# Tanh with a bias for some tiles at the entry and in the second half of an additive attention, and another order of a second norm

### What is the reference?

```python
def _L0_conv_ref(...):          # neighbourhood attention, 8 heads, 7 x 7 keys
    ...
    y = x + out * gate
    return (y - mu) / jnp.sqrt(var + 1e-05) * ln_g + ln_b

def _L1_attn_ref(inputs, Wt, Wx, bh, Wa, ba):       # per image: 1024 queries, 1024 keys, 32 units
    q = jnp.einsum('bld,du->blu', inputs, Wt)
    k = jnp.einsum('bld,du->blu', inputs, Wx)
    h = jnp.tanh(q[:, :, None, :] + k[:, None, :, :] + bh)
    e = jnp.einsum('biju,u->bij', h, Wa[:, 0]) + ba[0]
    a = jax.nn.softmax(e, axis=-1)
    return jnp.einsum('bij,bjd->bid', a, inputs)

x = _L0_conv_ref(x, ...)
t = _to_tokens(x)
t = t + _L1_attn_ref(_ln_t(t), ...)                 # _ln_t: the second norm, no weights
t = t + _L1_ffn_ref(_ln_t(t), ...)                  # top-1 of 8 experts, capacity 1.25
```

### What was edited?

Units 0 and 4 are made by ScalarE alone, as eight tanh instructions of 512 columns which read the keys and take the query as their bias. So are the last two of eight tiles in units 1 to 3, and the last of four (1024 columns) in units 36 to 63, where VectorE and GpSimd each do 512 columns fewer per unit. The other tiles are summed and get one tanh, as before. The first keys are copied by VectorE, ahead of the last block's head sums. The second norm of blocks 4 to 7 runs in one stretch ahead of the steps: blocks 4 and 5 are weighed by GpSimd one round earlier, block 6 and 7 are done by VectorE together. TensorE turns the first tokens one round earlier, runs 16 short matmuls at step 1, and makes the second keys at step 2 in place of step 1.

```diff
+BIASED = (0, CH // 2)
+HEAVY = range(36, T // 2)
...
-    gate = lambda u: FIRST if u < NEW_KEYS[1] else KEYS_1 if u < NEW_KEYS[2] else project_step(NB - 1) + 9
-    return [u for u in range(T) if max(u - DEPTH + 1, gate(u)) == t]
+    gate = lambda u: KEYS_1 if u < NEW_KEYS[2] else project_step(NB - 1) + 9
+    return [u for u in range(NEW_KEYS[1] + 1, T) if max(u - DEPTH + 1, gate(u)) == t]
+
+def own_tiles(u):
+    return 0 if u in BIASED else 6 if u < NEW_KEYS[1] else 3 if u in HEAVY else 8
...
         def pool_part(u, n):
...
+            if u in HEAVY:
+                return (0, L) if n < 2 else (0, HL)
...
@@ gpsimd
-            scale_rows(2, 4, 7)
-            weigh_rows("lng", ALU.mult, 4, 7)
-            weigh_rows("lnb", ALU.add, 4, 7, done=True)
+            scale_rows(2, 4, 6)
+            weigh_rows("lng", ALU.mult, 4, 6)
+            weigh_rows("lnb", ALU.add, 4, 6, done=True)
...
-                    if lo < hi:
+                    if lo < hi and n < own_tiles(u):
...
-            for t in range(FIRST, END):
+            key_query_sums(1)
+            key_query_sums(2)
+            normal_rows(2, 4, 6)
+            key_query_sums(3)
+            for t in range(KEYS_1, END):
...
-                if t == FIRST + 2:
-                    normal_rows(2, 4, 7)
@@ tensor
+            pe.wait_ge(n_ready, NG * RS)
+            query_columns(0, 1)
             values(RS - 1)
-            query_columns(0, 1)
+            key_half(0, 2)
+            sums(BS - 1)
+            query_key_rows("wqe", 2, 3, q_done)
+            spread(BS - 1)
+            pe.wait_ge(pta_ready, chunks_before(RS) - RS)
+            query_key_rows("wqo", 2, 4, q_done)
+            project(BS - 1)
             pe.wait_ge(ptd_ready, RS)
-            pe.wait_ge(pta_ready, chunks_before(RS) - RS)
-            key_half(0, 5)
-            query_key_rows("wqe", 2, 2, q_done)
-            query_key_rows("wqo", 2, 3, q_done)
-            query_key_rows("wk", 2, 4, k_done)
+            query_key_rows("wk", 2, 5, k_done)
...
-            for t in range(FIRST, END):
+            for t in range(END):
+                if t == 1:
+                    keep_clock(16, 6)
+                if t == KEYS_1 + 1:
+                    pe.wait_ge(q_ready, 6)
+                    turn_tokens(1, 3)
+                    pe.wait_ge(k4_ready, 1)
+                    query_columns(1, 2)
+                    pe.wait_ge(k_ready, 3)
+                    key_half(1, 5)
@@ scalar
-            heads_out(BS - 1)
             act.wait_ge(q4_done, 1)
             nc.scalar.activation(q4[:, 0:P], bank(1, 0, P), ACT.Identity, bias=c_("bh")).then_inc(q4_ready, 1)
-            keys_out(0, 5)
-            query_rows(1, 0, 0, 2)
-            query_rows(1, 0, 1, 3)
-            act.wait_ge(k_done, 3)
-            nc.scalar.activation(kT[:, 0:512], bank(4), ACT.Identity, bias=c_("bk")).then_inc(k_ready, 1)
+            heads_out(BS - 1)
 
             def hidden_units(t):
-                act.wait_ge(pool_sums, t + 1)
-                act.wait_ge(dve_sums, t + 1)
-                nc.scalar.activation(ring[t % DEPTH], ring[t % DEPTH], ACT.Tanh).then_inc(h_ready, 1)
+                tiles, own = tiles_of_unit(t), own_tiles(t)
+                if own < len(tiles):
+                    known = 1 if t < NEW_KEYS[1] else 2
+                    act.wait_ge(k4_ready, known)
+                    act.wait_ge(q4_ready, known)
+                    if t >= DEPTH:
+                        act.wait_ge(h_used, t - DEPTH + 1)
+                    for at, k0, keys, m, _, _ in tiles[own:]:
+                        last = nc.scalar.activation(ring[t % DEPTH][:, at:at + keys], k4[:, k0:k0 + keys], ACT.Tanh,
+                                                    bias=q4[:, m:m + 1])
+                if own:
+                    to = tiles[own][0] if own < len(tiles) else QPG * L
+                    act.wait_ge(pool_sums, pool_summed(t))
+                    if dve_summed(t):
+                        act.wait_ge(dve_sums, dve_summed(t))
+                    last = nc.scalar.activation(ring[t % DEPTH][:, 0:to], ring[t % DEPTH][:, 0:to], ACT.Tanh)
+                last.then_inc(h_ready, 1)
...
+                if t == 0:
+                    query_rows(1, 0, 0, 3)
+                    query_rows(1, 0, 1, 4)
+                    act.wait_ge(k_done, 3)
+                    nc.scalar.activation(kT[:, 0:512], bank(5), ACT.Identity, bias=c_("bk")).then_inc(k_ready, 1)
@@ vector
+            keys_out(0, 2)
+            inverse(BS - 1)
+            dve.wait_ge(ln_rows, 2)
+            dve.wait_ge(y_ready, 7)
+            row_stats(4, 7)
+            scaled(BS - 1)
+            gated(BS - 1)
+            dve.wait_ge(y_ready, BS)
+            row_stats(7, 8)
+            scale_late(0, 4, 8)
+            dve.sem_inc(ln_last, 1)
+            link.end()
+            normal_rows(y_all, 6, 8)
+            weigh_rows(6, 8)
+            row_stats(6, 8)
+            scale_late(0, 6, 8)
+            link.end()
+            normal_rows(x_all, 6, 8)
+            dve.sem_inc(t_ready[1], 1)
...
-                if t == FIRST:
-                    dve.wait_ge(ln_rows, 2)
-                    row_stats(4, 7)
-                    scale(4, 7, lnh[:, 4:7], lnw[:, 4:7])
-                    dve.sem_inc(ln_last, 1)
-                    link.end()
-                if t == FIRST + 3:
-                    dve.wait_ge(y_ready, BS)
-                    row_stats(7, 8)
...
```

### What does the profiler show before the change?

One profiled execution on the slowest core, in us unless ns is written; L12 is line 12 of the kernel. 1 busy time (PEld: TensorE's weight loads), 2 busy tenths in 40 slices (PEclk: granted clock), 3 DMA queues, 4 the chain that ended last, 5 costly groups with the idle time before them and its releaser, 6 DMA issues.

```text
span 712.1 us, 12354 instructions
## 1 busy us (share of the span) xinstructions
PE 548.5 (77%) x4512; PEld 272.0 (38%) x4512; DVE 516.3 (73%) x1442; ACT 571.3 (80%) x364; POOL 506.1 (71%) x588
## 2 busy tenths in 40 slices
PE   6997835999898969798939577676776666758994
PEld 3665621434343434354304122221231222237783
DVE  2677767877989797888865896977878778633456
ACT  3675637899999997999977999999999999920531
POOL 1002167997979778998998998989798798611474
PEclk9999975999999989899988899999999999977998
DMA  8600100100000000000800000000000000001400
GB/s 307 211 2 2 60 1 1 60 1 5 1 12 3 12 0 14 1 9 5 323 0 13 0 12 9 5 12 1 13 9 4 12 10 5 10 3 34 132 25 27
DMA packets 14108, 24.32 MB, mean 34 GB/s; under 512 B 1296, under 2 KB 11058, under 8 KB 13024
## 3 DMA queue, kind: packets, MB, share of 16 engines
q1 hardware_dynamic: 12640, 20.63, 8.5%
q0 software_dynamic: 1408, 2.91, 1.2%
HBM read 16.79 MB, written 7.37 MB: 34 GB/s over the span
## 4 chain that ended last, share of the span: by engine, by line
PE 32%; issue 21%; DVE 21%; ACT 17%; POOL 8%; DMA 1%; DVEq 0%; POOLq 0%; SPq 0%; ACTq 0%
ACT front L1148 15%; PE ps L895 9%; POOL front L581 5%; DVE front L1427 5%; PE ps L693 3%; PE ps L1056 3%; PE ps L1046 3%; PE ps L915 2%; DVE back L1236 2%; PE ps L722 2%; PE ps L741 2%; PE ps L732 1%; DVE back L1263 1%; POOL y_all L540 1%; PE ps L938 1%
## 5 line engine op out<-in xcount | busy, mean ns | idle before, releaser
L1148 ACT ACTIVATE front<-front 128x4096 f32<-128x4096 f32 x128 | 454.9, 3605 | 36.8 <-POOL front L581 24.9
L581 POOL TENSOR_SCALAR front<-k,q 128x1024 f32<-128x1024 f32 (+1 forms) x464 | 413.5, 908 | 42.3 <-PE ps L895 33.5
L895 PE MATMUL ps<-front,cst 128*32 128x512 f32 x2048 | 261.0, 630 | 80.4 <-ACT front L1148 73.5
L1427 DVE TENSOR_SCALAR front<-ps,q 128x512 f32<-128x512 f32 (+1 forms) x256 | 213.8, 878 | 22.0 <-PE ps L895 17.4
L895 PEld LDWEIGHTS ps<-front,cst 128*32 128x32 f32 x2048 | 55.9, 113 | 200.3 <-ACT front L1148 99.8
L1088 ACT ACTIVATE back<-back,mn 128x320 f32<-128x320 f32 (+1 forms) x128 | 62.4, 537 | 14.2 <-DVE mn L1236 14.2
L540 POOL TENSOR_SCALAR y_all<-y_all,mvs,lny 128x128 f32<-128x128 f32 x15 | 11.7, 786 | 74.2 <-DVEq L1392 58.9
L1236 DVE CUSTOM_DVE_ANT_0 back<-ps,back 128x320 f32<-128x320 f32 (+1 forms) x128 | 54.0, 469 | 12.5 <-PE ps L693 10.4
L1459 DVE COPY ptm<-ps 128x512 f32<-128x512 f32 x32 | 22.1, 692 | 38.2 <-PE ps L906 36.7
L693 PE MATMUL ps<-conv 32*128 32x320 f32 (+1 forms) x256 | 38.3, 477 | 4.9 <-DVE mn L1236 4.8
L1263 DVE COPY back<-ps 128x512 f32<-128x512 f32 x44 | 30.2, 686 | 7.5 <-PE ps L732 7.3
(11 more groups left out here) (146 smaller groups left out, 658.9 us busy)
## 6 DMA issues: line engine op xcount, KB each, us to landing
back<-in_w SPq DMA_DIRECT2D x2, 2048.0 KB, 10.8
xbuf<-rec SPq DMA_DIRECT2D x1, 2720.0 KB, 21.3
back<-in_top SPq DMA_DIRECT2D x2, 1024.0 KB, 6.2
back<-in_bottom SPq DMA_DIRECT2D x2, 1024.0 KB, 6.5
front<-xbuf SPq DMA_DIRECT2D x2, 720.0 KB, 7.0
back<-in_inner SPq DMA_DIRECT2D x1, 1280.0 KB, 10.6
back<-in_b SPq DMA_DIRECT2D x1, 1280.0 KB, 16.1
xT<-in_xT SPq DMA_DIRECT2D x4, 256.0 KB, 6.4
```

Of the source, the lines that this page charges most:

```text
L581: last = nc.gpsimd.tensor_scalar(ring[u % DEPTH][:, at + lo:at + hi], k4[:, img * L + k0 + lo:img * L + k0 + hi], q4[:, m:m + 1], 1.0, ALU ...
L895: last = nc.tensor.matmul(bank(to)[c * U:(c + 1) * U, :], c_("wa", U - QPG - QPG * row, 2 * U - QPG - QPG * row), ring[t % DEPTH][:, at:at ...
L1148: nc.scalar.activation(ring[t % DEPTH], ring[t % DEPTH], ACT.Tanh).then_inc(h_ready, 1)
L1427: last = nc.vector.tensor_scalar(ring[u % DEPTH][:, at + lo:at + keys], ps[:, base + k0 + lo:base + k0 + keys], q4[:, m:m + 1], None, ALU.add)
```

### How long did it take before?

| | |
|---|---|
| median of three runs | 715.55 us |
| profiled execution, its own time | 713.9 us |
| its span | 712.1 us |
| busy PE / DVE / ACT / POOL | 548.5 / 516.3 / 571.3 / 506.1 us |
| ACT, tanh of the units (L1148) | 128 of 3605 ns, 454.9 us |
| its idle time behind GpSimd's sums (L581) | 24.9 us |
| POOL, sums of the units (L581) | 464, 413.5 us |
| DVE, sums of the units (L1427) | 256, 213.8 us |

### What did the forecast say?

The prediction took the kernel, where the change acts first, to be bound by the entry into the passage, with ScalarE waiting for sums and keys. 715.5 - 11.6 (entry) - 4 (late units) = 700 us; predicted 700.5, range 694 to 708.

### What happened to the run time?

Change in run time: -3.0%.

The changed kernel takes 695.28 us (median of 4 runs, 691.04 to 695.78) against 715.56: a ratio of 0.9701, with a 95% interval of 0.9653 to 0.9749. In a second comparison it took 691.28 against 715.93, 0.968 (0.965 to 0.971). It is faster by 20 to 25 us.

What follows compares the result with a forecast made beforehand.

Steps and rivals of the forecast that it cites:

- 11.6 for the entry: Entry, up to where ScalarE is saturated: 126.7 - 113.5 (second keys) - 1.6 (unit 4's longer form) = 11.6 us won.
- 4 for the late units: Units 36 to 63: of 14.2 us of ScalarE waits at most 8.6 winnable; 4 counted, TensorE being busy 46.3 of 50.
- unit 0's sums would no longer bind: Start of the entry: units 0 and 4 need no sums, where ScalarE had idled from 95.5 to 105.07 before unit 0.
- Eight biased tanhs of 512 columns: Unit 0 on ScalarE: 0.65 us per biased tanh, 5.2 us for the unit, from 92.2 to 97.4.
- units 1 to 3 as 4.05: ScalarE in the entry: units 1 to 3 take about 4.05 us each, ending at 111.7.
- The first half's keys: Start of the entry: keys of the first half there at about 92 us, as before.
- The second half's keys: Entry, ahead of unit 4: second keys come at about 113.5 us, after block 7's norm and the token turn.
- forecast near 108: Second norm in the entry: block 7's norm chain, without the interleaved unit sums, ends near 108 us.
- the stretch from TensorE's turning of the tokens to the keys: Entry, after block 7's norm: token turn, queries and keys take 5.4 us, as from 117.1 to 122.5 before.
- a second instruction per unit: Units 36 to 63: ScalarE gains a second instruction per unit, about 0.2 us each, 5.6 us in all.
- nothing from 400 to 600 us would absorb the gain: From 400 to 600 us: ScalarE is busy in full, so nothing there absorbs or adds.
- The forecast's case for a slower kernel: Entry: extra ScalarE instructions on a saturated engine, GpSimd's late unit 3 delaying it, nothing won: 722 us; slower 0.05.

### Why the time fell as forecast, and which terms were off

**Main cause.** ScalarE, which sets the pace of the tanh layer, waited less in two places, and the two gains add up. At the entry into the layer (units 0 to 4) the keys of the second half (token blocks 4 to 7) are ready earlier, and units 0 and 4 wait for no sums (ScalarE stood idle 9.52 us ahead of unit 0 and now does so for 1.37); in units 36 to 63 GpSimd keeps up. With the entry's changes alone the kernel took 702.92 us against 716.0, with the late form alone 707.28: 13.1 and 8.7 us, 21.8 together, where the whole change gave 20.3 (695.28 against 715.56) and, timed once more, 24.6. ScalarE has no less to do, it is even busier (578.3 against 571.3 us); its waits for sums fell from 36.8 to 8.5 us.

The forecast added up to 15.6 us, 11.6 for the entry and 4 for the late units, and so put the time at 700 us. Both places were right; both terms were too small, the second by more than half.

**The entry: forecast 11.6, measured 13.1.** The forecast said that unit 0's sums would no longer bind and that ScalarE would wait for the norm of the last block and the keys behind it. In the changed kernel's trace the two chains end together: the second half's keys are there 0.1 us before ScalarE is free for unit 4, so neither is the limit alone. Where TensorE was slower, ScalarE did wait for these keys (0.84 us with the entry's changes alone). From the last copy of the first stage to the first softmax of the layer it takes 53.29 us instead of 67.83. By the traces the 14.5 us are 4.6 from a norm that starts earlier (GpSimd weighs two blocks one round sooner and VectorE does the rest), 5.75 from its steps, 1.5 from the stretch to the keys, and 2.7 from unit 4 made without sums. Two of these were put to a test. With unit 4 summed again, from keys to unit 5 it took 8.54 us instead of 5.82, and ScalarE waited 4.95 for GpSimd. With the norm back in its old order it started 4.2 us later. What the 5.75 are made of is argued and not parted by a run: no unit sums between the steps, one chain of small steps less, and no scratch of it in SBUF. Nor was unit 0 put back to sums by itself, so what its form is worth alone is not shown. In the kernel with the entry's changes alone the stretch was 54.19 us, 13.6 less than before, which fits the 13.1 of its median.

**Single terms.** Eight biased tanhs of 512 columns were taken as 5.2 us and took 5.03; units 1 to 3 as 4.05 and took 3.88 each. The first half's keys were put at about 92, as before the change, when they were there at 92.89; they came at 94.92. The second half's keys were put at 113.5 and came at 113.16, and this was luck, since the stage before took 2.5 us longer in this execution. Counted from its last copy, the keys took 22.2 us and not the 25.0 of the forecast, for two reasons. The norm ended 18.0 us behind that copy and not 19.5 (109.00, forecast near 108). And the stretch from TensorE's turning of the tokens to the keys was taken over as 5.4 us and took 3.9. It had been read off at a granted clock of 0.50, 1.2 GHz: the clock fell between 96 and 100 us, where TensorE was busy 0.38 of 4 us, and was still at 0.50 when it made the keys. In the changed kernel's trace it is 1.00, 2.4 GHz, and the keys' product takes 1.12 us instead of 2.08. The Trainium skill (TensorE: Matmul & The Clock Gate, "What's actually happening") names just these two levels, and the traces agree. Whether the 16 short matmuls bring this about is open. Without them the clock was 0.50 from 104 to 112 and the entry 1.3 us longer, too little to show in the medians (692.17 and 691.28); but in three further traces with the matmuls in place the clock fell too, and the keys' product took 1.77 to 2.08 us.

The Trainium skill (ScalarE: Activation LUTs, "What ACT_TABLE_LOAD costs") gives 280 ns and 0.833 ns per column for an activation with a bias, of which 93 overlap. By that page eight of 512 columns would take 5.0 us as an estimate, close to the 5.03 of the trace.

**The late units: forecast 4, measured 8.7.** The forecast took 14.2 us of ScalarE's waits, less 5.6 for a second instruction per unit, and cut the rest by about half because TensorE was nearly full. The cost was right: a second instruction is 0.19 us per unit, 5.3 in all. The gain was mis-sized twice. The waits were counted from 260 to 375 us only, 14.2 us, while the same shortage of GpSimd went on until the first units of the second image, 20.1 us to 400. And half of what was left was then struck off because TensorE was busy 46.3 of 50 us there. It was still busy 44.6 of 50 in the changed kernel while ScalarE ran at 48.1 of 50: a high busy share of TensorE was no limit here. With the late form alone in the kernel before, ScalarE's waits for sums fell from 20.1 to 6.4 us, those for GpSimd from 19.1. Of what then remains, 5 us in one piece end with the sums of the first unit of the second image, behind its keys; so in the whole change part of the lead (22 us at the end of unit 63) is given back there, to 18.75. The forecast had no such term.

**No give-back later.** That nothing from 400 to 600 us would absorb the gain was right: the lead is 18.75 us at block 7 and 18.7 at block 15.

**The way to the other side.** The forecast's case for a slower kernel was that extra ScalarE work lands on a saturated engine while GpSimd's unit 3 is late. GpSimd's sums for unit 3 end at 108.9 and ScalarE comes to them at 110.6. What did lengthen the entry in the runs was something else: the order of the norm's work on VectorE, 5.8 us of it, and small VectorE steps beside GpSimd's sums, 4.6. With only the order of the norm put back, steps of 0.16 us took 0.62 to 0.63 beside GpSimd's sums and the kernel took 701.8 us; with their scratch in PSUM they took 0.17 and it took 696.84. This is one reason why the new order, in which these chains of steps have their scratch in PSUM, does better.

### What carries over to other kernels?

Where one engine sets the pace, list its waits by the unit before which they stand, through the whole stage and over its border, and give each a cause. The waits that went, less what the cure cost that engine, were the gain here within a microsecond (13.7 - 5.3 = 8.4, measured 8.7). Not all that are listed go: of the 20.1 us, 6.4 stayed, 5.0 of them behind the keys of the second image. An activation with a bias makes the sum of a row and a column for 0.19 us of ScalarE per extra instruction in these units, and is the thing to use where the summing engines have no lead: at a start, and where they fall behind. Compare a stretch between two events of the same kernel, not times from the start, when the stage ahead of it varies by more than the effect.

### What did the runs show of the hardware?

VectorE's small steps (128 x 3) beside GpSimd's tensor_scalar with SBUF operands took 0.62 to 0.63 us with all tensors in SBUF, one for each of GpSimd's 0.67 us instructions, and 0.16 to 0.17 with GpSimd idle, or with the scratch in PSUM. One step is an exception: the first of the turn, which picks its three columns out of the statistics, took 0.17 beside GpSimd's sums too.

A VectorE tensor_scalar from SBUF to SBUF on 128 columns took 8.03 us beside a run of 18 of GpSimd's sums and ended 0.08 us after it. That is the time of twelve sums, so it did not wait for one instruction of the other engine alone. In the kernel before, the same instruction took 0.37 us in the middle of the same run. In the changed kernel two such instructions took 1.50 us together and ended at 103.15, also 0.08 us after a run of GpSimd's sums, but they began only 1.4 us before its end. The Trainium skill (SBUF — State Buffer, "SBUF: two separate sides") has VectorE and GpSimd share one pair of ports as an exclusive lock, by which the one that comes second waits. The 0.63 us steps agree; the 8.03 us go beyond one instruction, and there the measurement decides. That the lock is the cause was not tested by itself, and what makes the wait 8 us in one kernel and nothing in another stays open; that the slow steps go with SBUF operands beside GpSimd's sums is shown.

A faster step ahead can cost more than it saves: 1.8 us less in one turn of the kernel before made it 6.4 us slower (722.34 against 715.97), with a later VectorE instruction at 8.03 us in place of 0.37.
